# Regrouping the last stage of a language-model block: 22 jobs picked by matmul and 10 gathered, three masks and two additions in other places, one store on another queue

**Profiler page.** One profiled execution on the slowest core, in us unless ns is written; L12 is line 12 of the kernel. 1 busy time (PEld: TensorE's weight loads), 2 busy tenths in 40 slices (PEclk: granted clock), 3 DMA queues, 4 the chain that ended last, 5 costly groups with the idle time before them and its releaser, 6 DMA issues.

```text
span 79.0 us, 1833 instructions
## 1 busy us (share of the span) xinstructions
PE 69.8 (88%) x530; PEld 58.7 (74%) x532; DVE 57.4 (73%) x187; ACT 36.8 (47%) x109; POOL 46.6 (59%) x82
## 2 busy tenths in 40 slices
PE   4999998686999479999999999999999989999900
PEld 1295375355874338998999999999999969999800
DVE  1149986787899799634844776998889999995330
ACT  2986914314335853872555566966603051313100
POOL 7896734960268880887886868506740568685000
PEclk9999999999999999999999999999999999999995
DMA  0889999999700000012100700001211013755952
GB/s 20 258 283 305 388 387 426 433 415 413 297 17 8 0 0 6 21 46 74 36 9 5 202 0 13 0 0 33 66 33 42 8 33 109 256 183 186 312 176 81
DMA packets 5473, 11.02 MB, mean 140 GB/s; under 512 B 1272, under 2 KB 3772, under 8 KB 5080
## 3 DMA queue, kind: packets, MB, share of 16 engines
q1 hardware_dynamic: 3578, 8.37, 28.3%
q10 hardware_dynamic: 1134, 1.66, 5.9%
q0 software_dynamic: 752, 0.88, 4.3%
HBM read 8.06 MB, written 2.84 MB: 138 GB/s over the span
## 4 chain that ended last, share of the span: by engine, by line
PE 45%; DVE 36%; issue 8%; DVEq 4%; ACT 2%
PE ps L904 11%; PE ps L702 6%; PE ps L867 5%; PE ps L839 5%; PE ps L738 5%; DVE pick_late L1239 4%; DVE acc L1210 4%; PE ps L711 4%; PE ps L876 3%; DVE y L1198 3%; DVE pick_early L1239 3%; DVE sort_pick L1129 2%; DVE stats L980 2%; DVE expert_weights L1152 2%; DVEq L1124 2%
## 5 line engine op out<-in xcount | busy, mean ns | idle before, releaser
L644 ACT ACTIVATE act_hid<-ps,expert_weights 128x128 f32<-128x128 f32 x52 | 14.9, 369 | 8.2 <-PE ps L867 7.5
L867 PE MATMUL ps<-xT,expert_weights 128*128 (+1 forms) x104 | 14.0, 278 | 0.3
L876 PE MATMUL ps<-expert_weights,act_hid 128*128 (+1 forms) x104 | 13.6, 276 | 0.0
L867 PEld LDWEIGHTS ps<-xT,expert_weights 128*128 128x128 f32 x104 | 12.6, 192 | 0.6 <-issue 0.6
L876 PEld LDWEIGHTS ps<-expert_weights,act_hid 128*128 128x128 f32 x104 | 12.6, 192 | 0.0
L545 POOL DMA_INDIRECT attention<-table_rows,tok_place x8 | 8.1, 1017 | 5.8 <-DMA table_rows<-acc 3.7
L904 PE MATMUL ps<-table,pick_late 128*128 128x256 f32 x80 | 11.4, 291 | 0.1
L702 PE MATMUL ps<-zeros 128*128 128x512 bf16 x26 | 9.8, 485 | 1.2 <-DVE zeros L963 1.2
L904 PEld LDWEIGHTS ps<-table,pick_late 128*128 128x128 f32 x80 | 10.1, 189 | 0.3 <-DVE pick_late L1239 0.3
L522 POOL DMA_INDIRECT rows_by_expert<-wide_rows,source_int x6 | 7.4, 1239 | 3.6 <-issue 3.6
L529 POOL DMA_INDIRECT tok_place<-row_places,tok x8 | 7.9, 992 | 2.4 <-issue 2.4
(11 more groups left out here) (163 smaller groups left out, 134.1 us busy)
## 6 DMA issues: line engine op xcount, KB each, us to landing
expert_weights<-w SPq DMA_DIRECT2D x1, 2064.0 KB, 12.4
expert_weights<-w SPq DMA_DIRECT2D x1, 2048.0 KB, 16.8
mm_in<-x_mm SPq DMA_DIRECT2D x1, 1536.0 KB, 7.4
out<-attention ACTq DMA_DIRECT2D x5, 256.0 KB, 2.9
b_sb<-b SPq DMA_DIRECT2D x1, 512.0 KB, 17.6
acc<-rows_by_expert SPq DMA_DIRECT2D x1, 390.0 KB
table_rows<-acc SPq DMA_DIRECT2D x5, 64.0 KB, 1.5
w<-weights SPq DMA_DIRECT2D x1, 260.0 KB, 2.7
```

Source lines behind the costliest of these rows:

```text
L644: act.activation(act_hid[:, b % 2, c, :], ps_hid[b % 2][:, c, :], ACT.Gelu, bias=w1_step[b][:, F + c:F + c + 1]).then_inc(gelu_done, 1)
L867: mm = pe.matmul(ps_hid[b % 2][:, c, :], w1_step[b][:, c * P:(c + 1) * P], xT[:, one(b, b - experts[b]), :], start=True, stop=True)
L876: mm = pe.matmul(ps_y[b % 2], act_hid[:, b % 2, c, :], w2_sb[:, one(b, experts[b]), c, :], start=(c == 0), stop=(c == FC - 1))
```

**Starting point.**

| | us |
|---|---|
| median of 3 runs (80.6 to 81.56) | 81.04 |
| the profiled execution, its own time | 80.81 |
| its span in the profile | 79.0 |
| PE busy (share of the span) | 69.8 (88%) |
| DVE busy | 57.4 (73%) |
| POOL busy | 46.6 (59%) |
| ACT busy | 36.8 (47%) |

**Computes.**

```python
h = _L0_tok_ref(x, ...)                       # a row of 128 for each token
h = h + _L0_attn_ref(_layernorm(h), ...)      # softmax((q - k) * SCALE) * v: no mixing of tokens
h = h + _L0_ffn_ref(_layernorm(h), ...)       # one of 8 experts by argmax, times its probability
```

**Modification.** Two jobs move from the matmuls to the gathers (24 and 8 become 22 and 10), so there are 11 groups in place of 12. Of the second part's masks, those of tiles 3, 4 and 5 move from the steps 9 and 10 to behind the splits of the last two tiles, and the one of tile 2 from step 9 to step 10. The joins of groups 4 and 5 stand between the last masks. The groups' last three stores are of one group each, and the last one is issued by SyncE, behind its stores of gathered jobs.

```diff
-MM_JOBS = 24
+MM_JOBS = 22
...
-STORES = ((0, 2), (2, 4), (4, 6), (6, 8), (8, 10), (10, 11), (11, GROUPS))
-COPIES_AHEAD = (4, 4, 8, 8, 10, 11, 11)
+STORES = ((0, 2), (2, 4), (4, 6), (6, 8), (8, 9), (9, 10), (10, GROUPS))
+COPIES_AHEAD = (4, 4, 8, 8, 9, 10, 10)
...
-    SECOND = {9: (0, 1, 2), 10: (3, 4, 5)}
+    SECOND = {9: (0, 1), 10: (2,)}
...
-        DMA_PARTS = ((0, 4), (4, 6), (6, DMA_JOBS))
+        DMA_PARTS = ((0, 4), (4, 8), (8, DMA_JOBS))
...
                 sp.dma_start(out[0:DMA_TOKENS, :].rearrange("(p j) n -> p j n", p=P)[:, a:b, :],
                              got[:, a:b, :]).then_inc(out_done, 16)
+            a = STORES[-1][0] * GROUP
+            sp.wait_ge(made_done, GROUPS)
+            sp.dma_start(out[DMA_TOKENS:, :].rearrange("(p j) n -> p j n", p=P)[:, a:, :], made[:, a:, :]
+                         ).then_inc(out_done, 16)
             sp.wait_ge(out_done, 16 * (len(DMA_PARTS) + len(STORES)))
...
-            for (a, b), ahead in zip(STORES, COPIES_AHEAD):
+            for (a, b), ahead in zip(STORES[:-1], COPIES_AHEAD):
...
             high_and_low(TILES - 2)
             rest_and_low_of_last()
+            for t in range(3, TILES):
+                picking(t, 1)
             for t in range(TILES):
                 picking(t, 2)
             for c in range(FIRST_GROUPS):
                 join(c)
             for t in range(TILES):
                 picking(t, 3)
-            for c in range(FIRST_GROUPS, GROUPS):
+                if t == 2:
+                    join(4)
+                    join(5)
+            for c in range(6, GROUPS):
                 join(c)
```

**Estimate beforehand.** The gather tail alone was to bound the kernel: last gather starts at 72.7, lands 3.7 later at 76.4, two stores follow, span ends at 79.5, half a microsecond above 79.0; forecast 81.5 us, range 80.3 to 82.7.

**Outcome.** New time over old: 1.042, so slower.

The changed kernel takes 84.84 us, median of 4 runs (83.86 to 85.17), beside 81.15 us before: a ratio of 1.042, 95% interval 1.030 to 1.054. It is slower by 3.7 us, outside the range of the forecast, 80.3 to 82.7. The profiled execution took 84.94 us with a span of 83.0.

The account below looks back on a forecast made before the run.

Parts of the forecast that it names:

- follow each other every 1.33 us: Gathers at the kernel's end: each was to start 1.33 us behind the one before, as in the kernel before.
- The gathers start about 1.5 us sooner: Start of the gathers, which wait for the last tile in memory: 60.7 in place of 62.2, as three masks leave.
- The tenth gather starts at 72.7: Start of the last of ten gathers: 60.7 + 9 x 1.33 = 72.7, 1.2 us later than the last before.
- The last gather lands within 2.6 to 4.8 us, with 3.7 in the sum: Last gather's landing time, the open term: 2.6 us median, 4.8 the last one before; with 3.7 it lands at 76.4.
- The matmul tail gets shorter and the gather tail decides: Kernel's end: one group fewer takes about 1.4 us off the matmuls' last sum; the gathers and their stores alone decide.
- Two more gathers spend what the earlier start gives: Gathers at the kernel's end: ten in place of eight more than spend the gain of starting about 1.5 us sooner.
- The strongest way to the slower side: Last gather caught among stores, landing in 4.8 us: a time of 82.6 us; slower by over 1% had chance 0.35.

**Why the prediction was wrong.**

The forecast was 81.5 us, no change that matters; the kernel takes 84.84, 4.2% slower. A gather is one indirect DMA of 128 rows that GpSimd issues, held when its row is much longer than the usual 0.95 to 1.05 us; a mask is one comparison on VectorE, wide with 1,024 or 768 elements, narrow with 512; masks that stand one behind the other are a run. The step that failed is that the gathers "follow each other every 1.33 us": the sum took every gather to cost what gathers had cost beside masks before, wherever it comes in VectorE's list. The first gather takes 5.02 us in place of 1.05, and the second 1.91. **The main cause of the loss is that the three moved masks put the first gathers where VectorE's run of masks holds GpSimd until the run is over.** The first gather ended 1.08 us behind the start of the operation that follows the run, and the gathers are the chain that ends the kernel. With those masks moved alone, in the kernel before with its 8 gathers, the time was 84.96 us beside 80.99. With all else of the change and the masks left in place it was 81.24 beside 80.99. With VectorE idle at that moment the first gather took 0.98 us. With the same nine masks in another order, the wide ones first, it took 1.04 from the same start. Those two kernels were no faster, 84.13 and 84.09 us in one run each, since their masks came later for TensorE and the last sum ended at 80.05 and 79.19; so no run has the moved masks, a free gather and an early matmul tail together.

Point by point:

- *The gathers start about 1.5 us sooner.* Right in kind: 61.30 against 62.19, 0.9 us sooner in these two executions. The last tile was finished 0.9 us sooner (58.72 against 59.62 for the start of its last operation). The forecast read 1.49 us from the masks of tiles 0 to 2; the three that moved had taken 1.38 (57.35 to 58.73). And TensorE's last expert matmuls ran 0.46 us later in the execution after (56.51 against 56.05). The clock is a likely part of the reason: in that execution TensorE stood idle from 6.90 to 8.55 us, and its granted clock was 0.50 (1.2 GHz) between 7.7 and 14.5 us, where the kernel before shows 1.00 (2.4 GHz). In the execution with small reductions behind the wide masks, which has the changed kernel's instructions up to the first of them, the clock was 1.00 in that stretch and the last tile came at 58.35, 1.27 us sooner than before. Two other executions with that clock had it at 57.26 and 57.34, so one execution of a kernel does not fix this step closer than about 1 us.
- *The tenth gather starts at 72.7.* It starts at 77.66, 4.96 later. Four terms make that up: the start, 0.6 later than forecast; the first gather, 5.02 in place of about 0.96, so 4.06; the second, 1.91 in place of 0.96, so 0.95; and nine steps that without a hold are 1.26 and not 1.33, so 0.63 less. With the three masks left in place and all else changed, the tenth gather started 11.99 us behind the first (62.49 and 74.48), 1.33 a step as forecast; with the masks moved too it was 16.36.
- *The last gather lands within 2.6 to 4.8 us, with 3.7 in the sum.* It landed after 2.8: the third store was issued at 80.46. The two stores that followed ended the span 2.5 us later, where the sum had 3.0. These two terms gave back 1.4 us; 79.5 + 4.96 - 1.4 is the span of 83.0.
- *The matmul tail gets shorter and the gather tail decides.* Both right in kind: the last sum ends at 74.66 against 75.76, 1.10 us of the 1.4 counted, and the end hangs on the gathers.
- *Two more gathers spend what the earlier start gives.* Not tested as such: without the moved masks there is no earlier start. All of the change but the moved masks gave a ratio of 1.006, interval 0.996 to 1.017.
- *The strongest way to the slower side* was a late landing of the last gather. It was the wrong risk. The trace before held a hint of the right one: its gathers beside masks stood 1.33 us apart, two wide masks of 0.667 us each, and each came 0.11 to 0.13 us ahead of the end of a mask or join. Without masks beside them they stand 1.26 apart in the kernel after. They were running in step with VectorE's list, which hints that they depended on it.

Why a gather gets through at the change from one wide mask to the next but not at a narrow mask of the same run is open, and so is what in the chip makes it wait. A gather was held 0.02, 0.04, 0.06, 0.19 and 0.46 us into a wide mask, the last of these 0.20 us ahead of the change from wide to wide, and also 0.11 and 0.09 us ahead of the change from a narrow mask to a wide one; it got through 0.11 to 0.15 us ahead of the change between two masks of 1,024 elements and, in one case, 0.19 us ahead of the change between two of 768. The third gather of the changed kernel even got through 0.03 us into the first of two masks of 768 elements. No run separates the narrow mask's type (bf16 out) or its width from its place in the run.

The Trainium skill, "SBUF — State Buffer", section "SBUF: two separate sides", says that a DMA issued by GpSimd starves while VectorE runs an operation in a mode that uses two ports, since GpSimd then can't write the descriptors. The trace agrees in kind, with 0.98 us beside an idle VectorE and 5.02 beside masks; no run here shows the ports themselves. The same section of the Trainium skill has the loser wait until the one instruction in its way has ended. Here the measurement decides otherwise: the held gather waited through the rest of a run of six masks, about 4 us.

**What to carry to other kernels.**

A gather that GpSimd issues beside a run of VectorE's masks has no fixed price: it was anything from 1.0 to 5.2 us by its place in the run, so a change that moves either of the two has to be counted for the hold, up to the full run of masks that was the longest one here. Where gathers stand apart by a whole number of another engine's operations, ask whether that is a dependence and not their own speed. And to bring an operation forward is only a gain if what it then runs beside lets it work: here moving three masks gave an earlier start of 0.9 us and cost a hold of 4 us.

**What the runs showed of the hardware that was not expected.**

- A small VectorE operation between two masks is hardly a pause. With reductions of 0.19 us behind every wide mask the next mask started 0.12 us behind the reduction's start, and the first gather was still held: 4.68 us.
- The order of VectorE's masks, with TensorE's waits for them made to match, moves the first gather from 5.02 to 1.04 us, with the same start to 0.01 us.
- Masks can be longer beside a gather that gets through: in the changed kernel two masks of 768 elements beside the third gather, which took 0.95 us, took 1.35, where three of them take 1.67 and two therefore about 1.14 (the next one follows 0.53 us behind). That it is the gather which makes them wait is likely and was not tested.

```profile
68.81 1.35 DVE L1243 TENSOR_SCALAR pick_late<-mm_in,acc 128x768 fp32r<-128x768 f32 x2
```
